# The lag between scores and turned weights in the wide attentions, three steps in place of two

## The diff under test

A constant takes the place of the 2 in the loops of TensorE, ScalarE and VectorE and in the table of the ring, and it is 3. The step's turns and the copies of them stand three steps behind its scores. The turned inverse of a unit, its value products, the inversion and the outputs stay at the steps where they were. So the turned blocks of a unit's widest tile now stand in the step of the turned inverse of the unit before, and those of tile 0, 2 and 1 in the three steps after it; the sequence of blocks in the ring changes with that.

```diff
@@ -553,6 +553,7 @@
 
 TILES = (3, 0, 2, 1)
 BIG = 3.0e38
+LAG = 3
 
 
 class TurnTable:
@@ -563,8 +564,8 @@
         for i in range(steps + TPB):
-            if 2 <= i < steps + 2:
-                s, qt = (i - 2) // TPB, TILES[(i - 2) % TPB]
+            if LAG <= i < steps + LAG:
+                s, qt = (i - LAG) // TPB, TILES[(i - LAG) % TPB]
@@ -782,8 +783,8 @@
                     scores(i)
-                if 2 <= i < STEPS + 2:
-                    turn(i - 2)
+                if LAG <= i < STEPS + LAG:
+                    turn(i - LAG)
@@ -825,8 +826,8 @@
                     exps(i, 0)
-                if 2 <= i < STEPS + 2:
-                    copy_turned(i - 2)
+                if LAG <= i < STEPS + LAG:
+                    copy_turned(i - LAG)
```

## The program it belongs to

```python
q = l2norm(q) * q_scale
k = l2norm(k) * k_scale                       # one key and value head for all 16 query heads
sim = jnp.einsum('bhid,bjd->bhij', q, k) * SCALE
sim = sim + attn_bias
causal = jnp.triu(jnp.ones((n, n + 1), dtype=bool), k=2)
sim = jnp.where(causal, neg, sim)
sim = jnp.where(m, sim, neg)
attn = jax.nn.softmax(sim, axis=-1)
out = jnp.einsum('bhij,bjd->bhid', attn, v)
```

## Where the time went without the edit

| | |
|---|---|
| time, median of 3 | 2347.35 us (2344.11 to 2347.87) |
| time of the profiled execution | 2349.86 us, span 2348.1 us |
| TensorE matmul busy | 1970.4 us, 84% of the span |
| VectorE, ScalarE, GpSimd busy | 1270.1, 984.8, 656.8 us |
| mean granted TensorE clock | 0.919 |

### Its profile

The page is one execution under the profiler, slowest core; times in us unless marked ns, Lnnn a source line. Parts: engine busy times, 40 slices in busy tenths (PEclk is TensorE's granted clock), DMA queues, the critical chain, the costliest instruction groups (busy, mean ns, idle before and its releaser), DMA issues. The chain is left out here.

```text
span 2348.1 us, 34236 instructions
## 1 busy us (share of the span) xinstructions
PE 1970.4 (84%) x10759; PEld 1080.1 (46%) x10820; DVE 1270.1 (54%) x3455; ACT 984.8 (42%) x2474; POOL 656.8 (28%) x737
## 2 busy tenths in 40 slices
PE   3799889969999766998588779978878786899698
PEld 2455545544564333555346534435445352555443
DVE  4777547737755463774656444354434435776243
ACT  1566236616633312662124423334434343565133
POOL 0177100008723201771020020024224130574000
PEclk8899979989999987999799889989999998899799
DMA  2720020012300002210000012100000005000121
GB/s 57 186 54 1 5 73 1 1 48 85 95 3 1 21 3 65 82 55 9 20 19 2 3 54 72 36 7 11 6 15 0 16 10 150 32 1 1 38 69 48
DMA packets 86281, 85.53 MB, mean 36 GB/s; under 512 B 23570, under 2 KB 63155, under 8 KB 86131
## 3 DMA queue, kind: packets, MB, share of 16 engines
q1 hardware_dynamic: 86130, 83.70, 12.7%
HBM read 82.96 MB, written 16.42 MB: 42 GB/s over the span
## 5 line engine op out<-in xcount | busy, mean ns | idle before, releaser
L117 ACT ACT_TABLE_LOAD x40 | 51.3, 1283 | 237.9 <-PEq L90 237.8
L801 ACT ACTIVATE l0b_at_S<-l0b_at_S,l0b_at_nmax 128x513 f32<-128x513 f32 (+3 forms) x128 | 71.2, 557 | 54.4 <-DVE l0b_at_nmax L845 38.6
L801 ACT ACTIVATE l1b_at_S<-l1b_at_S,l1b_at_nmax 128x513 f32<-128x513 f32 (+3 forms) x128 | 71.2, 557 | 54.3 <-DVE l1b_at_nmax L845 39.6
L801 ACT ACTIVATE l0a_at_S<-l0a_at_S,l0a_at_nmax 128x512 f32<-128x512 f32 (+3 forms) x128 | 71.0, 555 | 48.5 <-DVE l0a_at_nmax L845 48.5
L801 ACT ACTIVATE l3b_at_S<-l3b_at_S,l3b_at_nmax 128x513 f32<-128x513 f32 (+3 forms) x128 | 71.1, 556 | 46.2 <-DVE l3b_at_nmax L845 30.3
L801 ACT ACTIVATE l0c_at_S<-l0c_at_S,l0c_at_nmax 128x513 f32<-128x513 f32 (+3 forms) x128 | 71.2, 557 | 45.1 <-DVE l0c_at_nmax L845 29.1
L845 DVE CUSTOM_DVE_ANT_0 l0b_at_S<-l0b_at_psS,l0b_at_S,l0b_nnull 128x512 f32<-128x512 f32 (+3 forms) x128 | 65.0, 546 | 45.4 <-PE l0b_at_psS L735 34.0
L845 DVE CUSTOM_DVE_ANT_0 l1b_at_S<-l1b_at_psS,l1b_at_S,l1b_nnull 128x512 f32<-128x512 f32 (+3 forms) x128 | 65.0, 546 | 45.3 <-PE l1b_at_psS L735 33.6
L677 POOL TENSOR_TENSOR l1b_at_S<-l1b_at_bias,mask_bk 128x1024 f32<-128x1024 f32 (+1 forms) x64 | 87.7, 1404 | 0.0
L677 POOL TENSOR_TENSOR l0c_at_S<-l0c_T,mask_bf 128x1024 f32<-128x1024 f32 (+1 forms) x64 | 87.7, 1403 | 0.0
L677 POOL TENSOR_TENSOR l0b_at_S<-l0b_at_bias,mask_bk 128x1024 f32<-128x1024 f32 (+1 forms) x64 | 87.7, 1404 | 0.0
(11 more groups left out here) (1121 smaller groups left out, 4972.5 us busy)
## 6 DMA issues: line engine op xcount, KB each, us to landing
bias_copies_l0c<-bias_table_l0c SPq DMA_DIRECT2D x1, 5112.0 KB, 26.4
bias_copies_l0a<-bias_table_l0a SPq DMA_DIRECT2D x1, 5112.0 KB, 28.3
bias_copies_l3b<-bias_table_l3b SPq DMA_DIRECT2D x1, 5112.0 KB, 27.2
l0c_T<-bias_copies_l0c SPq DMA_DIRECT2D x4, 1024.0 KB, 8.9
l0a_T<-bias_copies_l0a SPq DMA_DIRECT2D x4, 1024.0 KB, 8.4
l0b_at_bias<-in_fside_16xSxS SPq DMA_DIRECT2D x16, 256.0 KB, 3.6
l1b_at_bias<-in_fside_16xSxS SPq DMA_DIRECT2D x16, 256.0 KB, 3.6
l2f_x_w<-in_L_ffn_W SPq DMA_DIRECT2D x16, 256.0 KB, 3.0
```

Source lines behind the costliest of these rows:

```text
L117: act.activation(st.sb(f"table_{func.name}{n}", [P, 1])[:, :], x, func, scale=0.0)
L801: act.activation(x, x, ACT.Exp, bias=nmax[:, s % 2, qt, h:h + 1], scale=-1.0, accum_out=rsum[:, s % 2, qt, h:h + 1]).then_inc(probs, 1)
```

## On the chip

Change in run time: -0.63%.

With a lag of three the kernel took 2331.98 us (median of 4 runs, 2329.45 to 2334.40) against 2347.61 us (4 runs) before: a ratio of 0.9937, 95% interval 0.9919 to 0.9954, so 15.6 us less. The profiled execution took 2334.40 us, its span 2332.6 us; TensorE's matmuls were busy for 1969.8 us (1970.4 before) and VectorE for 1271.9 us (1270.1). No work went away. The mean granted clock of the profiled execution was 0.916 (0.919 before), so the gain is not more time at full clock. The interval puts the gain between 10.8 and 19.0 us; beside the first four experiments the kernel before took 2345.11 us (21 runs), 13.1 us above the 2331.98.

A forecast was written before the change was run, and what follows sets the result against it. TensorE was taken as the limit, its work unchanged; 0 us from slack, 1 to 2 us lost in the fills and small losses in some units gave 2349 us, range 2343 to 2361 us.

The forecast's parts named there:

- That TensorE is the limit: All five wide attentions: TensorE sets the time, and the change removes none of its work, only moves the queue's order.
- 99.68% busy, so nothing waits: Third attention, window of 100 us: TensorE is 99.68 us busy, and its units follow each other evenly.
- the deeper lag buys slack that no wait needs: 0 us: TensorE's turns: neither engine feeding them ends later than they do, so deeper lag gains 0 us in 80 units.
- issue: TensorE's weight loads between two kinds of work: pause some 0.2 us (0.24 us) even where nothing is waited for.
- The slack that a deeper lag gives: Turns of the widest tile, from 605.34 on: their exponentials ended a whole step before, so slack gains 0 us.
- The narrow place after the change: Bank of the inverse: VectorE's 0.69 us copy ends about 0.3 us before the inverse; small losses in some units.
- Start and end of a stage: Fill of each of five stages: one step with no turn, some 0.3 us each, together 1 to 2 us.

The follow-up runs named there:

- the first four experiments: Against the kernel before: lag two, copy early 2345.39 us; copy late 2380.32 us; lag three, old exponentials waited for 2334.04 us; lag three in second attention only 2343.09 us.

## Review

### Why the prediction was wrong

It forecast 2349 us, no change, in 2343 to 2361 us, and the kernel took 2331.98 us. A unit is one pair of heads of one batch, 16 in each of the five wide attentions.

- **The main cause of the 15.6 us**: with a lag of two, TensorE waits in each unit for VectorE, which in one step does two negations (its pass over a tile's scores, for both heads), the copy that frees the bank of the turned inverse, and the outputs that free the only bank of the value products. The stretch from tile 2's scores to the next values therefore takes 3.57 us, while TensorE's own work there needs about 3.3. The lag of three moves two more turned blocks into that stretch (it stays 3.56 us) and out of the rest of the unit, which shrinks by 0.2 us: 8.90 to 8.68 us a unit, 14 units in four attentions, 12.3 us. These 12.3 us and the 1.1 of the second attention are the gain of the steady units; what the starts and ends of the stages add and take is below. That VectorE holds the unit is shown by a kernel that keeps the lag of two and only lets VectorE do the copy and the outputs earlier: the stretch falls to 3.31 us, the unit to 8.64, and the kernel takes 2328.5 us against 2346.45 us. With the outputs put ahead of that copy, so that it ends later, the unit took 9.45 us and the kernel 2380.32 us, in one run. That the lag of three acts through the same waits follows from the traces, not from a run of its own: in the four attentions VectorE still sets the stretch, whose length stays, and in the second one, where with a lag of three no wait is left, the unit is 8.58 us, the same as with the copy and the outputs earlier. With the copy alone taken earlier the wait only moved to the values (2345.39 against 2345.11 us); with the outputs alone taken earlier the copy still held the unit at 8.86 us (2341.97 us, not told apart from before).
- **That TensorE is the limit** was right as far as its busy time went, but the step "99.68% busy, so nothing waits" does not follow. A matmul's end is modelled in the profile, and a wait of 0.2 us did not show in it: the busy share was 99.68% and then 100.00% while 632 matmuls in 100 us became 650. The Trainium skill ("Perfetto Trace Analysis", section "Identifying the Most-Contended Engine") calls matmul busy time no good measure of how close TensorE is to its best, and weight loads' busy time a better one. The trace agrees: weight loads rose from 53.54 to 54.83 us in 100, by 2.4%, as the unit shrank by 2.5%.
- **The step that failed**: "the deeper lag buys slack that no wait needs: 0 us". The pause of 0.24 us in the weight loads ahead of the turned inverse was taken for the one that stands at every change of kind, put down to "issue". It was a wait for the copy that ended at 607.32, 0.12 us before the inverse's first weight load at 607.44; that copy's row was read for the new order only. Without the copy in its way the inverse starts 0.27 us after the two turned blocks ahead of it, in place of 0.47. The second wait, of the values for the outputs that free their only bank, did not stand in the prediction at all. In place of 0 us the waits cost 0.26 us a steady unit in four attentions (8.90 to 8.64 us with both removed), and the lag of three took back 0.22 of them.
- **The slack that a deeper lag gives** was looked for only in the waits of the turns for their exponentials, and that part was borne out. Making the turns of the lag of three wait for the exponentials of the lag of two kept the gain (2334.04 us). The lag acted by moving work, not by giving slack.
- **The narrow place after the change**, the copy that frees the inverse's bank, was to end 0.3 us before the inverse. It ends at 605.24 us, 0.12 us before the inverse's first weight load (605.36), the same distance as before, where the load had waited for it: the margin was not there. It costs next to nothing all the same: the inverse starts 0.93 us after its eight turned blocks begin, as it does in the second attention, where the copy has ended 0.3 us before the load.
- **Start and end of a stage**: the forecast had 0.3 us for the start of each stage, 1 to 2 us in all, and nothing for its end. The end costs more. The last unit takes 5.45 us in place of 5.13 and its last values start 3.74 us after its inverse in place of 2.87, 1.2 us more in each of four attentions and 1.1 in the second. In these two traces the first inverse comes 0.6 to 1.2 us sooner in each; but kernels with one lag, two, varied from 23.0 to 25.1 us up to the first inverse of the third attention, so that part is not shown to be the lag's. With both, the four attentions together are 10.9 us shorter in the traces, against the 12.3 of their steady units.
- **The second attention**: 5.2 us of the difference of the two profiled spans (15.5 us) lie in it, 4.1 of them in its first unit, at a granted clock of 0.50 for 17.1 us in place of 27.3. The shorter stretch also came with a lag of two, in the kernel with the copy alone taken earlier and in the one with the outputs ahead of the copy, so it does not need the lag of three; whether the lag has a part in it stays open. Only some 1.1 us (13 units, 8.66 us on average to 8.58) is the mechanism above, here the wait of the values for the outputs: before, they start 0.55 or 0.69 us after the inverse, after 0.53. With the lag of three in this attention alone the kernel was 2.0 us faster (0.5 to 7.3).

### What to carry to other kernels

An engine that is 99% busy can still wait in each round: compare the starts, from one round to the next, with the sum of its work, and look a tenth of a microsecond back from each start for an end on another engine, whatever the wait is put down to. Where one engine frees two banks in a row, taking one wait away can move next to nothing, as here (0.00 and 0.04 us a unit, against 0.26 for both); look for the stretch that its instructions set as a whole, and then either put other work beside it or spread its instructions into its idle times. The Trainium skill ("Perfetto Trace Analysis", section "Optimization Strategy") takes the same gap, repeated on the engine that should be full, as a sign that PSUM or SBUF may have no room for the next tile; here the gap of 0.2 us stood in every steady unit of four attentions, and it was the bank of the value products and a bank of the ring of three that were waited for, as the kernel with both of them freed earlier shows (no kernel had more banks).

### What the runs showed of the hardware

The short stretch at a low clock at the start of the second attention does not need the change. TensorE went to 0.50 (1.2 GHz) 2.3 to 3.8 us after the stage's first scores in every trace, and back to 1.00 (2.4 GHz) after either 17.1 or 27.3 us: 27.3 us before and in the two kernels with the outputs early, 17.1 us in the three kernels with the lag of three there, but also 17.1 us with a lag of two in the kernel with the copy alone taken earlier and in the one with the outputs ahead of the copy. Before the fall TensorE was busy for 2.22 of 4 us (316 to 320 us, kernel before), and in the stretch at 0.50 it is marked busy all the time. The longer stretch costs some 3.7 us (with a lag of two the first unit took 13.9 to 14.0 us or 10.3 to 10.4). Windows of the lag of three, and of the kernel with the outputs early alone (the last but two number is the granted clock):

```profile
326.00:336.00 10.00, 10.00 (x38) 5.51 (x36) 5.13 (x19) 5.66 (x19) 0.61 (x1) 0.51 0.01 2
336.00:346.00 10.00, 10.00 (x66) 5.00 (x64) 6.60 (x23) 5.92 (x19) 0.62 (x1) 1.00 0.00 0
```

```profile
328.00:338.00 10.00, 10.00 (x38) 6.07 (x39) 5.93 (x21) 6.04 (x19) 0.61 (x1) 0.50 0.01 2
338.00:348.00 10.00, 10.00 (x38) 4.30 (x34) 4.20 (x13) 2.49 (x9) 0.61 (x1) 0.52 0.00 0
```

The matmuls in 10 us rise from 38 to 66 with the clock while the busy time stays 10.00. Why the stretch is of one length or the other stays open: no two traces are of the same kernel. That one kernel's clock varies is seen in the runs without a trace: over 21 runs of the kernel before, the mean granted clock was 0.917 to 0.921, and 10 us more at half speed would lower it by some 0.002 (an estimate: half of 10 us in 2345). The Trainium skill ("TensorE: Matmul & The Clock Gate", section "What's actually happening") says that the number of matmuls that one kernel starts with at the slow clock varies from run to run; the two lengths with one lag agree with that but do not show it.

A wait that the profile did not name has a mark in these traces: the same distance from another engine's end in every unit. In the four attentions, in every steady unit, the weight load of the inverse starts 0.12 us after the end of the copy before, after, with the outputs ahead of the copy and with the outputs alone taken earlier; with the copy taken earlier, alone or with the outputs, it starts 0.38 us after. The first value product starts 0.15 us after the end of the outputs before, after, and with the copy alone taken earlier; with the outputs ahead of the copy it starts 1.3 us after, with the outputs ahead of the negations 2.2 us or more. With the lag of three both marks are still there, so VectorE still sets that stretch.

Between a group of turned blocks and the next kind of work TensorE needs some 0.15 us more than the blocks themselves (0.37 us for two blocks ahead of scores, with the lag of three), but from one turned group to the next only some 0.06 us (0.27 or 0.28 us for two blocks ahead of an inverse that waits for nothing, with both taken earlier).
